# Loading the residual input as bf16 through GpSimd's queue, without a cast on ScalarE

**Trace summary.** One profiled execution on the slowest core, in us unless ns is written; L12 is line 12 of the kernel. 1 busy time (PEld: TensorE's weight loads), 2 busy tenths in 40 slices (PEclk: granted clock), 3 DMA queues, 4 the chain that ended last, 5 costly groups with the idle time before them and its releaser, 6 DMA issues.

```text
span 2682.6 us, 20185 instructions; the slowest of 8 cores (2669.2 to 2682.6 us)
## 1 busy us (share of the span) xinstructions
PE 1979.0 (74%) x8591; PEld 856.7 (32%) x8762; DVE 229.0 (9%) x162; ACT 342.2 (13%) x477; POOL 384.9 (14%) x296
## 2 busy tenths in 40 slices
PE   0599999999999999983654564444398888888820
PEld 0244444444444444441211121111143333333300
DVE  0000000000000000042100030000500000000058
ACT  0000000000000000205532232212001111111110
POOL 1121221211212211000000000000600101010058
PEclk9999999999999999985766686666699999999965
DMA  9888989889899795220423252252066565656524
GB/s 146 84 74 80 88 77 88 80 78 91 78 85 79 70 85 50 40 32 0 71 59 63 59 91 47 62 86 52 4 62 60 49 61 48 62 47 63 48 90 161
DMA packets 481613, 184.51 MB, mean 69 GB/s; under 512 B 432883, under 2 KB 457587, under 8 KB 481268
## 3 DMA queue, kind: packets, MB, share of 16 engines
q0 software_dynamic: 461504, 148.93, 55.3%
q1 hardware_dynamic: 20020, 34.28, 4.0%
HBM read 315.32 MB, written 16.78 MB: 124 GB/s over the span
## 4 chain that ended last, share of the span: by engine, by line
PE 70%; DMA 8%; ACT 8%; POOL 5%; issue 5%; DVE 2%; another core or an unknown queue 1%; ACTq 0%; POOLq 0%; DVEq 0%; SPq 0%
PE psA L335 19%; PE psB L335 18%; PE psA L981 16%; PE psA L772 7%; DMA xjit<-xT 7%; POOL ob L1070 2%; POOL ob L1066 2%; ACT sqtmp L1013 1%; ACT sqtmp L808 1%; ACT xjb L750 1%; PE psA L906 1%; PE psA L392 1%; PE psB L392 1%; PE psA L989 1%; PE psB L1030 1%
## 5 line engine op out<-in xcount | busy, mean ns | idle before, releaser
L335 PE MATMUL psA<-xb,cwb 128*128 128x512 bf16 x2258 | 498.1, 379 | 102.4 <-DMA cwb<-cw 99.9
L335 PE MATMUL psB<-xb,cwb 128*128 128x512 bf16 x2258 | 496.6, 378 | 2.5
L335 PEld LDWEIGHTS psA<-xb,cwb 128*128 128x128 bf16 x2304 | 223.4, 97 | 375.8 <-issue 102.0
L335 PEld LDWEIGHTS psB<-xb,cwb 128*128 128x128 bf16 x2304 | 223.1, 97 | 275.0
L298 POOL DMA_DIRECT2D cwb<-cw x144 | 164.8, 1168 | 843.6 <-PE psA L335 415.0
L772 PE MATMUL psA<-a1b,wsB 128*128 128x512 bf16 x253 | 108.0, 602 | 9.4 <-ACT sqtmp L808 8.6
L981 PE MATMUL psA<-x1bA,wsA 128*128 128x512 bf16 x503 | 112.4, 379 | 1.6 <-DVE hb L916 1.1
L981 PE MATMUL psA<-x1bA,wsB 128*128 128x512 bf16 x501 | 112.5, 379 | 0.6
L824 PE MATMUL psB<-sqtmp,ones_s 128*128 128x512 bf16 x31 | 17.3, 558 | 127.5 <-ACT sqtmp L808 127.2
L772 PE MATMUL psA<-a1b,wsA 128*128 128x512 bf16 x250 | 103.0, 580 | 5.4 <-DMA wsA<-projw 3.7
L824 PE MATMUL psA<-sqtmp,ones_s 128*128 128x512 bf16 x31 | 16.9, 546 | 119.6 <-ACT sqtmp L808 119.2
(11 more groups left out here) (166 smaller groups left out, 1494.2 us busy)
## 6 DMA issues: line engine op xcount, KB each, us to landing
cwb<-cw POOLq DMA_DIRECT2D x144, 512.0 KB, 21.0
xjit<-xT SPq DMA_DIRECT2D x64, 256.0 KB, 2.7
wsA<-Wt POOLq DMA_DIRECT2D x16, 1024.0 KB, 11.9
wsB<-Wt POOLq DMA_DIRECT2D x16, 1024.0 KB, 11.9
outT<-ob SPq DMA_DIRECT2D x64, 256.0 KB, 2.1
xb<-xT POOLq DMA_DIRECT2D x4, 2052.0 KB, 44.1
wsA<-projw POOLq DMA_DIRECT2D x8, 1024.0 KB, 9.5
wsB<-projw POOLq DMA_DIRECT2D x8, 1024.0 KB, 9.9
```

What stands on the lines that cost most here:

```text
L335: return e.matmul(pbank(bank), buf[:, (w * 32 + dc) * 128:(w * 32 + dc + 1) * 128], xb[:, dc * (T + 2) + tokc * 512 + w: dc * (T + 2) + to ...
```

**Old kernel.**

| what | value |
|---|---|
| time, median of 3 runs | 2,684.35 us |
| profiled execution: its own time | 2,684.21 us |
| profiled execution: span of the slowest core | 2,682.6 us |
| TensorE busy with matmuls | 1,979.0 us, 74% |
| ScalarE busy | 342.2 us, 13% |
| GpSimd busy | 384.9 us, 14% |
| chain that ended last: input loads (`xjit<-xT`) | 7% of the span |
| chain that ended last: their casts (L750) | 1% of the span |
| input loads: number, KB each, median from issue to landing | 64, 256 KB, 2.7 us |

**Reference program.**

```python
x = _layernorm(x + attn(x))   # attn: conv over 3 tokens -> q, k, v; block attention; wo; proj_w
x = _layernorm(x + ffn(x))    # ffn: x @ W.T + b, plus a low-rank term through A (16 x 16 rows) and B

# the end of attn and the first layernorm, where the change acts
o = jnp.einsum('bqhe,hed->bqd', o, wo) + bo          # (tokens, 1024)
y = x + (o.reshape(N, L, W_) @ proj_w + proj_b)      # (tokens, 4096)
m = jnp.mean(y, axis=-1, keepdims=True)
v = jnp.var(y, axis=-1, keepdims=True)
x = (y - m) / jnp.sqrt(v + 1e-5)
```

**Modification.** The input block is no longer loaded as float32 by SyncE's queue and cast by ScalarE. GpSimd issues a load that casts on the way, straight into the bf16 buffer that the identity matmul reads. The two float32 buffers and the 64 casts are gone, and so is the wait of the first two loads of half 1 for ScalarE. The loads keep their place in the program, which is now a place in GpSimd's order, and they wait for the same identity matmuls.

```diff
--- before.py
+++ after.py
@@ -205,8 +205,6 @@
     res1lo = sb("res1lo", REG1 + 32768, (128, 8 * TH), BF16)
     res1hi = sb("res1hi", REG2, (128, 24 * TH), BF16)
     a1b = sb("a1b", REG1 + 24576, (128, WC * TH), BF16)
-    xjit0 = sb("xjit0", REG0 + 49152, (128, TH), F32)
-    xjit1 = sb("xjit1", REG0 + 51200, (128, TH), F32)
     xjb0 = sb("xjb0", REG0 + 53248, (128, TH), BF16)
     xjb1 = sb("xjb1", REG0 + 54272, (128, TH), BF16)
     res2_lo = sb("res2_lo", REG2, (128, 16 * 1024), BF16)
@@ -730,7 +728,6 @@
 
         def emit_xj_load(dmc):
             par = dmc % 2
-            xbuf = xjit0 if par == 0 else xjit1
             xcb = xjb0 if par == 0 else xjb1
             sem = "x0" if par == 0 else "x1"
             xw = []
@@ -738,18 +735,12 @@
                 xw.append(xj_free[par])
             else:
                 xw.append(("tC", conv_all_mm))
-                if half == 1:
-                    xw.append(entry_cc)
-            def xdma(e, dmc=dmc, xbuf=xbuf, hofs=hofs):
+            def xdma(e, dmc=dmc, xcb=xcb, hofs=hofs):
                 return e.dma_start(
-                    out=xbuf[:, :],
+                    out=xcb[:, :],
                     in_=xT[dmc * 128:(dmc + 1) * 128, 1 + hofs:1 + hofs + TH])
-            S.op("sync", xdma, wait=xw, inc=sem, k=16)
-            ld = (sem, S.n(sem))
-            def xcast(e, xbuf=xbuf, xcb=xcb):
-                return e.activation(xcb[:, :], xbuf[:, :], AF.Copy)
-            S.op("scalar", xcast, wait=[ld])
-            xj_ld[dmc] = ("cC", S.n("cC"))
+            S.op("gpsimd", xdma, wait=xw, inc=sem, k=16)
+            xj_ld[dmc] = (sem, S.n(sem))
 
         emit_pw_load(0)
         emit_pw_load(1)
```

**After the run.** The kernel now needs 7.9% less time.

The changed kernel takes 2,474.5 us (median) against 2,684.0 us; the ratio is 0.9215, 95% interval 0.9205 to 0.9225. The span of the profiled execution, on its slowest core, fell from 2,682.6 to 2,473.4 us, by 209.2 us.

| stretch | before, us | after, us | difference |
|---|---|---|---|
| half 0: first projection matmul to last eviction | 270.8 | 171.0 | -99.8 |
| last eviction of half 0 to fourth of half 1 | 36.9 | 42.4 | +5.5 |
| half 1: fourth to last eviction, 28 blocks | 255.6 | 138.1 | -117.5 |
| last eviction of half 1 to first feed-forward matmul | 97.5 | 101.5 | +4.0 |
| everything else | 2,021.8 | 2,020.4 | -1.4 |

What follows compares the result with a forecast made beforehand. No engine was taken as full: TensorE waits for ScalarE's square, held behind a cast waiting for a load. Gains 180 + 25 = 205 us, less 36, 12 and 15, about 142 us: 2,542 us, range 2,490 to 2,605.

Steps and rivals of the forecast that it cites:

- The mechanism: Projection stage column blocks: wait and cast leave ScalarE's order; eviction, square and 1.3 to 1.5 us of idle TensorE remain.
- I take 5.2 us a block: Projection column blocks: 5.2 us each instead of 8.8, a gain of 3.6 us on about 50 blocks, 180 us.
- the 50 blocks of the sum: About 50 projection column blocks, each predicted to gain 3.6 us, 180 us in all.
- The 25 us for the dozen blocks of half 0: Projection blocks of half 0 between which attention runs: a predicted gain of 25 us.
- Loads behind weight loads: GpSimd's shared queue: every fourth block's load loses 3 us, 12 times, 36 us; first blocks of the halves, 12 us.
- The load of At, issued only at the end of the stage, makes the low-rank product 15 us late: End of projection stage: At issued some 10 us before the end instead of 75, low-rank product about 15 us late.
- The other side: Small loads on the shared queue land in 20 us, blocks over 11 us, about 2,830 us; slower given 0.02.

**Why the prediction was wrong.**

The main cause of the outcome is the one that was predicted. ScalarE works in order, and the cast that waited for an input load stood ahead of the square that TensorE waits for. With that cast moved one block later in the kernel before, every load and cast kept, it took 2,435.5 us instead of 2,684; with nothing but the wait put back, the changed kernel took 2,769.4 us instead of 2,474.5. ScalarE's wait for these loads was 142.1 us in the kernel before, 25.5 us with the cast moved, and 272.0 us with the wait put back.

- *The mechanism* (the wait and the cast leave ScalarE's order; eviction, square and some 1.5 us of idle TensorE remain): right. A block after the change that waits for no load and follows none that did has 1.49 us of idle TensorE, from the eviction and the square, and takes 4.02 us. That the cast itself is gone was worth nothing in such a block: with it kept, a block takes the same 4.02 us.

- *"I take 5.2 us a block"*: this is the step that failed. The trace of before had a block without a load at either level of TensorE's clock, 6.1 and 4.0 us, and the prediction took a value between them. Undisturbed blocks run at the higher level: 4.02 us. On the 50 blocks of the sum that is 50 x 1.2 = 60 us. The runs say the same: with the input loads issued ahead of the weight loads, the 48 blocks outside the attention took 194 us, where the kernel before took 430. That is 4.9 us gained a block; 3.6 had been predicted. The 25 us for the dozen blocks of half 0 between which attention runs were right: with their late first load included, they took 70 us instead of 96. Of the 4.7 us that an ordinary block lost, some 2.1 us were clock. The kernel before with useless matmuls in its idle gap shows it: its ordinary block fell from 8.7 to 6.6 us with the load still waited for, and the kernel became some 50 us faster.

- *Loads behind weight loads* (36 us for every fourth block, 12 us at the starts of the halves, 48 in all): the sum was right, and its two parts were not, which is partly luck. With the input load issued first the kernel took 2,425.7 us, 49 us less than the changed one; some 45 us of that lie in the blocks behind weight loads and 5 at the start of half 1. TensorE's wait of 10.8 us at the start of half 0 cost next to nothing, as the dozen blocks there took 70.2 us with it and 69.7 us with the order exchanged. Outside that dozen, TensorE's waits for input loads are 28 us of the difference (29.3 to 1.8). The rest I put down to what follows a wait, blocks of 5.4 to 6.1 us at the lower clock, which the prediction didn't have: with the order exchanged the granted clock of half 1 rose from 0.89 to 1.00.

- *The load of At, issued only at the end of the stage, makes the low-rank product 15 us late*: too much. From the last eviction of half 1 to the first feed-forward matmul it took 101.5 us against 97.5. It was issued late as foreseen, but it landed in 19.0 us instead of 27.1, and the kernel's wait there is for the loads of At and Bm together. Bm's last load is issued behind At's in both kernels and landed after it in both. TensorE waited for that one, 14.2 us before and 18.8 us after, as it took 17.4 us to land instead of 12.9.

- *The other side* (small loads land in 20 us on the shared queue, and the kernel becomes slower): did not come. They took 4.7 us in the median, 12.1 at most.

The range, 2,490 to 2,605 us, missed the time by 16 us, and that follows from the step of 5.2 us: with 4.0 us a block the sum would have been 2,482 us, and with the 4 us of the At step as well, 2,471 us, against 2,474.5 measured.

**What to carry to other kernels.**

An instruction that waits for a load belongs behind everything in its engine's order that another engine waits for, as far as its own result isn't wanted sooner; look there first for a wait that the busy shares don't show, since ScalarE was busy 13% here and held TensorE up for 4 us a block. Where TensorE idles in a loop, read the granted clock of that loop and price the loop without the wait that goes at the higher level: the clock gave back nearly as much of a block as the wait itself. When a load moves to a shared queue, issue the small urgent one ahead of the large one that has time; the order cost the changed kernel 49 us, a fifth of what it could have gained.

**What the runs showed of the hardware that was not expected.**

After a block in which TensorE waited 2.17 us for a load and 1.49 us for a square, the next block's eight matmuls took 3.19 us and then 1.89 us again one block later; with only 1.49 us idle in each 4.02 us the matmuls stayed at the higher level, and the granted clock of 28 such blocks, with the input load issued first, was 1.00. With 4.0 us idle in 8.8 us it was 0.65.

A load on SyncE's own queue is not independent of the loads on GpSimd's. In the projection stage of the kernel before, read load by load, the 23 input loads that were in flight together with one of GpSimd's loads took 4.5 us to land in the median, the 39 others 2.6 us. With the cast moved and the blocks at 4.02 us, where the loads follow each other more closely, the median of all was 4.6 us. The casting load could not have been put on SyncE's queue: the Trainium skill (DMA: Bandwidth & Descriptors, SWDGE vs HWDGE vs iDMA) states that a transfer which casts must be issued by GpSimd, and that only one queue is allocated to the software path that GpSimd uses. No run here tried another. That the order of issue alone took TensorE's waits for input loads from 42.7 to 5.4 us fits one queue, but doesn't prove it, as SyncE's loads were slower beside GpSimd's too.
